# Graph attention on one core: two of eight heads transposed on VectorE instead of TensorE, and regrouped by transfers

### What does this kernel compute?

```python
b, n, d = x.shape
q = (x @ Wq.T + bq).reshape(b, n, H, DK).transpose(0, 2, 1, 3)
k = (x @ Wk.T + bk).reshape(b, n, H, DK).transpose(0, 2, 1, 3)
v = (x @ Wv.T + bv).reshape(b, n, H, DK).transpose(0, 2, 1, 3)
logits = jnp.einsum('bhqd,bhkd->bhqk', q, k) / np.sqrt(DK)
logits = logits + jnp.log(jnp.clip(adj, ADJ_MIN, None))[:, None, :, :]
attn = jax.nn.softmax(logits, axis=-1)
out = jnp.einsum('bhqk,bhkd->bhqd', attn, v)
out = out.transpose(0, 2, 1, 3).reshape(b, n, d)
out = out @ Wo.T + bo
return _layer_norm(x + out, gamma, beta)
```

### Which lines change?

Heads 0 and 4, one of each quad, are transposed on VectorE, in blocks of 32 x 32, straight from the exponentials into one of three SBUF buffers (`turned_probs`). Sixteen transfers per unit, each of 32 partitions by 1 KB, put the 32-row groups in their places in `probs_T`, and the matmuls of these heads read `probs_T` in another order of columns. The other six heads go through TensorE as before. The units of a quad are ordered as four heads for the first tile, then four for the second, so that the turned units are 0, 4, 8 and 12. The product of a quad with the values is done in two blocks of 16 matmuls instead of seven. VectorE now copies four banks per pair (13 before) and ScalarE 20 (19 before). The two halves' buffers `x_hi` and `x_lo` become one pair of buffers, with a wait on the projection; some issues of SyncE move. What is left out below is the ring's bookkeeping, rewritten for units that take no bank, and renamed buffers.

```diff
-LOG_STEPS = (11, 14)
+LOG_STEPS = (10, 14)
...
-PV_STEPS = {1: (0,), 2: (1,), 3: (2,), 4: (3, 4), 5: (5,), 6: (6,), 7: (7,)}
+TURNED_HEADS = (0, 4)
+TURNED_SLOTS = 3
+PV_STEPS = {1: (0, 1, 2, 3), 4: (4, 5, 6, 7), 9: (0, 1, 2, 3), 13: (4, 5, 6, 7)}
 INV_STEP = 5
 OUT_STEP = 10
...
+VECTOR_TAKES_A = (4, 6, 12, 14)
+
+
+def unit(j):
+
+
+    return QH * (j // HALF) + j % QH, j % HALF // QH
+
+
+def turned(j):
+
+    return unit(j)[0] in TURNED_HEADS
...
+def evacuator(item):
+
+    return "vector" if item[0] == "a" and item[1] in VECTOR_TAKES_A else "scalar"
...
+        def in_place(n):
+
+            return 16 * GROUPS * GROUPS * ((n - 1) // TURNED_SLOTS + 1)
+
+        def straight_units(g, j):
+            return (UNITS - QT * len(TURNED_HEADS)) * g + sum(not turned(x) for x in range(j + 1))
+
+        def turned_units(g, j):
+            return QT * len(TURNED_HEADS) * g + sum(turned(x) for x in range(j + 1))
...
+            def regroup(g, j):
+
+                if not turned(j):
+                    return
+                head, t = unit(j)
+                n = turned_units(g, j)
+                if g > 0:
+
+                    sp.wait_ge(pv_done, QUADS * (g - 1) + j // HALF + 1)
+                sp.wait_ge(turned_ready, n)
+                placed = probs_T[j // HALF][:, head % QH].rearrange("p k q -> p (k q)").rearrange(
+                    "p (i t n) -> p i t n", i=GROUPS, t=QT)
+                for i in range(GROUPS):
+                    for gr in range(GROUPS):
+                        sp.dma_start(placed[gr * DK:(gr + 1) * DK, i, t, :],
+                                     turned_probs[(n - 1) % TURNED_SLOTS][i * DK:(i + 1) * DK, gr]
+                                     .rearrange("p k r -> p (k r)")).then_inc(regrouped[(n - 1) % TURNED_SLOTS], 16)
...
+                regroup(g, 0)
+                regroup(g, 2)
                 if last_of_batch and has_next:
 
                     wait_stored(b, (5, 4))
 
-                    sp.wait_ge(scores_ready, UNITS * g + 4)
+                    sp.wait_ge(scores_ready, UNITS * g + 6)
                     load_k(0, b + 1)
+                regroup(g, 4)
                 if has_next:
 
                     sp.wait_ge(scores_ready, UNITS * g + HALF)
                     load_q(0, g + 1)
                     if last_of_batch:
                         load_k(1, b + 1)
-                if not (isinstance(g, int) and g < 2):
+                if g >= 2:
                     store_out(g - 2)
+                regroup(g, 6)
                 if projecting:
                     store_projection(g, b, i, 0)
                 if i == 0 and has_prev:
 
                     sp.wait_ge(pv_done, QUADS * g)
                     load_v(1, b)
-                if last_of_batch and has_next:
-                    sp.wait_ge(scores_ready, UNITS * g + 12)
-                    load_k(2, b + 1)
+                regroup(g, 8)
                 if projecting:
                     store_projection(g, b, i, 1)
+                regroup(g, 10)
                 if has_prev:
 
                     sp.wait_ge(resid_ready, QT * g)
                 sp.dma_start(x_bo[:], x_rows[bass.ds(g * PAIR, PAIR), :]
                              .rearrange("(s p) d -> p s d", p=P)).then_inc(x_loaded, 16)
+                if last_of_batch and has_next:
+                    sp.wait_ge(scores_ready, UNITS * g + 14)
+                    load_k(2, b + 1)
+                regroup(g, 12)
                 if has_next:
 
                     sp.wait_ge(scores_ready, UNITS * g + UNITS)
                     load_q(1, g + 1)
                     if last_of_batch:
                         load_k(3, b + 1)
-                if projecting or i < PPB - 2:
-                    for t in range(QT):
-
-                        sp.wait_ge(log_adj_ready, QT * g + QT + t + 1)
-                        load_adj(t, g + 2)
+                more_adj = projecting or i < PPB - 2
+                if more_adj:
+
+                    sp.wait_ge(log_adj_ready, QT * g + QT + 1)
+                    load_adj(0, g + 2)
+                regroup(g, 14)
+                if more_adj:
+
+                    sp.wait_ge(log_adj_ready, QT * g + QT + 2)
+                    load_adj(1, g + 2)
...
-                if j % 4 == 0:
-
-                    pe.wait_ge(k_loaded[j // 4], 16 * GROUPS * (b + 1))
+                if j % HALF in (0, 2):
+
+                    pe.wait_ge(k_loaded[head // 2], 16 * GROUPS * (b + 1))
...
+                    for j in range(HALF * quad, HALF * quad + HALF):
+                        if turned(j):
+                            n = turned_units(g, j)
+                            pe.wait_ge(regrouped[(n - 1) % TURNED_SLOTS], in_place(n))
...
+                    if quad * QH + hh in TURNED_HEADS:
+
+                        probs = probs_T[quad][:, hh].rearrange("p k q -> p (k q)").rearrange(
+                            "p (i t k r) -> p k t i r", i=GROUPS, t=QT, k=KT)[:, kt]
+                    else:
+                        probs = probs_T[quad][:, hh, kt, :]
                     mm = nc.tensor.matmul(attn[hh * DK:(hh + 1) * DK, 0:PAIR],
                                           v_sb[:, quad, kt, hh * DK:(hh + 1) * DK],
-                                          probs_T[quad][:, hh, kt, :], start=(kt == 0), stop=(kt == KT - 1))
+                                          probs, start=(kt == 0), stop=(kt == KT - 1))
...
+                    if has_cur and not turned(j):
+
                         pe.wait_ge(probs_ready, UNITS * g + j + 1)
-                        free(("a", j))
+                        ring_free(g, ("a", j))
                         transposes(g, j, 0)
 
-                    for kt in PV_STEPS.get(j % HALF, ()):
+                    for kt in PV_STEPS.get(j, ()):
...
+                back_g, back_j = (g, j - LSLOTS) if j >= LSLOTS else (g - 1, j - LSLOTS + UNITS)
+                if back_g >= 0 and turned(back_j):
+
+                    dve.wait_ge(turned_ready, turned_units(back_g, back_j))
...
+            def turn(g, j):
+
+                n = turned_units(g, j)
+                dve.wait_ge(probs_ready, UNITS * g + j + 1)
+                if n > TURNED_SLOTS:
+
+                    dve.wait_ge(regrouped[(n - 1) % TURNED_SLOTS], in_place(n - TURNED_SLOTS))
+                nc.vector.transpose(turned_probs[(n - 1) % TURNED_SLOTS][:].rearrange("p g k r -> p k g r"),
+                                    neg_logits[j % LSLOTS][:].rearrange("p (k g r) -> p k g r", k=KT, g=GROUPS)
+                                    ).then_inc(turned_ready, 1)
...
+                        if turned(j):
+                            turn(g, j)
```

More of the change, by code:

```diff
@@ L57 @@
 assert OUTS_PAIR * PPB == OUTS * HALVES
-RING = 3
[L63 to L76, removed]
@@ L79, in unit @@
[L79 to L100, removed]
+STATS_STEPS = (12, 13)
+VECTOR_TAKES_A = (4, 6, 12, 14)
+def unit(j):
+    return QH * (j // HALF) + j % QH, j % HALF // QH
@@ new lines, in turned, with bank_uses @@
+def turned(j):
+    return unit(j)[0] in TURNED_HEADS
+RING = 3
+def bank_uses(g):
+    has_prev, has_cur, projecting = g > 0, g < PAIRS, g < PAIRS - PPB
+    order = []
+    for j in range(UNITS):
+        if has_cur and not turned(j):
+            order.append(("a", j))
+        if j == INV_STEP and has_prev:
+            order.append(("inv", 1))
+        if j == HALF + INV_STEP and has_cur:
+            order.append(("inv", 0))
+        if j - OUT_STEP in range(QT) and has_prev:
+            order.append(("out", j - OUT_STEP))
+        if j in PROJ_STEPS and projecting:
+            order.append(("proj", PROJ_STEPS.index(j)))
+        if has_cur and not turned(j):
+            order.append(("b", j))
+    return order
@@ new lines, in evacuator, with evacuated @@
+def evacuator(item):
+    return "vector" if item[0] == "a" and item[1] in VECTOR_TAKES_A else "scalar"
+RING_ORDER = [(g, item) for g in range(PAIRS + 1) for item in bank_uses(g)]
+PLACE = {entry: n for n, entry in enumerate(RING_ORDER)}
+EVACS = {"vector": [0], "scalar": [0]}
+for _g, _item in RING_ORDER:
+    for _engine, _counts in EVACS.items():
+        _counts.append(_counts[-1] + (_item[0] in "ab" and evacuator(_item) == _engine))
+def evacuated(g, item, engine):
+    return EVACS[engine][PLACE[g, item] + 1]
@@ L103, in graph_attention, with bank_of @@
+def bank_of(g, item):
+    return PLACE[g, item] % RING
 def graph_attention(nc, x, xT, adj, wqT, wkT, wvT, woT, bq, bk, bv, bo, gamma, beta, out):
@@ L137, in graph_attention @@
         x_raw = sb("x_raw", [P, DC, TOK])
-        x_hi = [sb(f"x_hi{h}", [P, DC, TOK], F32R) for h in range(HALVES)]
-        x_lo = [sb(f"x_lo{h}", [P, DC, TOK], F32R) for h in range(HALVES)]
+        x_hi = sb("x_hi", [P, DC, TOK], F32R)
+        x_lo = sb("x_lo", [P, DC, TOK], F32R)
+        turned_probs = [sb(f"turned_probs{s}", [P, GROUPS, KT, DK]) for s in range(TURNED_SLOTS)]
         proj_out = [sb(f"proj_out{s}", [P, 2, TOK], F32R) for s in range(2)]
@@ L161, in graph_attention @@
```

(68 more changed lines are left out.)

31 lines of the change are left out of this document (12 added, 19 removed).

### Where does the old version spend its time?

The page is one execution under the profiler, slowest core; times in us unless marked ns, Lnnn a source line. Parts: engine busy times, 40 slices in busy tenths (PEclk is TensorE's granted clock), DMA queues, the critical chain, the costliest instruction groups (busy, mean ns, idle before and its releaser), DMA issues.

```text
span 1293.8 us, 26904 instructions
## 1 busy us (share of the span) xinstructions
PE 1258.2 (97%) x10368; PEld 881.2 (68%) x10368; DVE 1033.0 (80%) x1876; ACT 1056.8 (82%) x1844; POOL 433.1 (33%) x359
## 2 busy tenths in 40 slices
PE   5899999999999999999999999999999999999996
PEld 5667677666767667667676776767677676666663
DVE  4788888888787888878888788888878888788883
ACT  3788888888888888888888888888888888888983
POOL 1223123443233442243442234432334422334424
PEclk9799999999999999999999999999999999999999
DMA  8833384334742367423663327543366333742210
GB/s 269 235 105 116 112 200 155 115 106 146 209 144 82 123 165 201 132 96 110 183 193 123 107 94 203 163 133 118 101 178 188 115 107 117 194 123 81 83 34 25
DMA packets 119741, 177.39 MB, mean 137 GB/s; under 512 B 10560, under 2 KB 82752, under 8 KB 119616
## 3 DMA queue, kind: packets, MB, share of 16 engines
q1 hardware_dynamic: 119616, 175.68, 46.1%
HBM read 126.36 MB, written 49.28 MB: 136 GB/s over the span
## 4 chain that ended last, share of the span: by engine, by line
PE 94%; DVE 2%; DMA 1%; ACT 1%; SPq 1%; POOL 0%; issue 0%; POOLq 0%; ACTq 0%; DVEq 0%
PE ring L495 37%; PE attn L515 22%; PE score L459 18%; PE ring L402 7%; PE ring L534 5%; PE ring L413 3%; PE ring L525 2%; DVE proj_out L724 1%; ACT proj_out L622 1%; PE proj L402 1%; DMA k_stack<-k_parts 1%; DMA k_parts<-k_out 0%; DMA x_raw<-xT 0%; SPq L252 0%; DVE neg_logits L752 0%
## 5 line engine op out<-in xcount | busy, mean ns | idle before, releaser
L495 PE MATMUL ring<-ident,neg_logits 128*128 128x128 f32 x4096 | 627.0, 277 | 5.8 <-DVE proj_out L724 4.6
L752 DVE CUSTOM_DVE_ANT_0 neg_logits<-score,log_adj 128x1024 f32<-128x1024 f32 x512 | 620.6, 1214 | 10.0 <-PE score L459 8.9
L639 ACT ACTIVATE neg_logits<-neg_logits,neg_max 128x1024 f32<-128x1024 f32 x512 | 591.8, 1156 | 36.4 <-DVE neg_max L752 28.4
L495 PEld LDWEIGHTS ring<-ident,neg_logits 128*128 128x128 f32 x4096 | 483.7, 141 | 202.2 <-issue 70.8
L690 ACT COPY probs_T<-ring 128x512 f32<-128x512 f32 x608 | 344.7, 585 | 116.3 <-PE ring L495 108.6
L807 DVE COPY probs_T<-ring 128x512 f32<-128x512 f32 x416 | 287.3, 691 | 160.5 <-PE ring L495 152.2
L459 PE MATMUL score<-k_stack,q_stack 128*128 128x512 f32 x1024 | 366.4, 439 | 10.1 <-DMA q_stack<-q_parts 8.3
L515 PE MATMUL attn<-probs_T,v_sb 128*32 128x256 f32 x4096 | 312.9, 389 | 0.7 <-ACT probs_T L690 0.7
L853 POOL TENSOR_SCALAR adj_in<-adj_in 128x1024 f32<-128x1024 f32 x64 | 177.2, 2783 | 42.3 <-DMA adj_in<-adj 42.3
L892 POOL TENSOR_TENSOR x_bo<-x_bo,bo_row 128x512 f32<-128x512 f32 x32 | 41.0, 1280 | 411.7 <-DMA x_bo<-x 411.7
L459 PEld LDWEIGHTS score<-k_stack,q_stack 128*128 128x128 f32 x1024 | 155.7, 192 | 13.2 <-issue 8.9
(11 more groups left out here) (56 smaller groups left out, 757.7 us busy)
## 6 DMA issues: line engine op xcount, KB each, us to landing
adj_in<-adj SPq DMA_DIRECT2D x64, 512.0 KB, 4.5
k_stack<-k_parts SPq DMA_DIRECT2D x128, 256.0 KB, 5.1
q_stack<-q_parts SPq DMA_DIRECT2D x256, 128.0 KB, 2.9
k_parts<-proj_out SPq DMA_DIRECT2D x28, 512.0 KB, 2.7
q_parts<-proj_out SPq DMA_DIRECT2D x28, 512.0 KB, 2.7
x_raw<-xT SPq DMA_DIRECT2D x16, 512.0 KB, 4.2
x_bo<-x SPq DMA_DIRECT2D x32, 256.0 KB, 2.9
out<-normed SPq DMA_DIRECT2D x32, 256.0 KB, 2.9
```

The source lines that it names most:

```text
L495: mm = nc.tensor.transpose(bank[:, k * P:(k + 1) * P], neg_logits[j % LSLOTS][:, kt * P:(kt + 1) * P], ident[:])
L639: nc.scalar.activation(neg_logits[j % LSLOTS][:], neg_logits[j % LSLOTS][:], ACT.Exp, bias=neg_max[j % LSLOTS][:], scale=-1.0, accum_out=r ...
L752: nc.vector.tensor_tensor_reduce(neg_logits[j % LSLOTS][:], score[j % 2][:], log_adj[t][:], -1.0, NEVER, ALU.add, ALU.min, neg_max[j % LSL ...
```

### What were the times without the change?

| | before |
|---|---|
| time, median of 3 | 1295.81 us (1295.53 to 1296.1) |
| profiled execution | 1295.61 us, span 1293.8 us |
| TensorE busy | 1258.2 us (97%) |
| VectorE busy | 1033.0 us (80%) |
| ScalarE busy | 1056.8 us (82%) |
| GpSimd busy | 433.1 us (33%) |
| transfers | 175.68 MB in 119616 packets, 46.1% of 16 DMA engines |
| mean granted TensorE clock | 0.991 |

### What did the forecast say?

TensorE bounded the kernel before; losing 120 us of transposes gave about 1175 us. SyncE's issuing queue was expected to eat part: 37 us per pair, 2 us less over 32 pairs, 1295 - 64 = about 1230 us, range 1175 to 1310.

### Faster or slower?

The edit cost 39.6% of the run time.

The changed kernel takes 1808.28 us (1805.51 to 1812.86, four runs), the kernel before 1295.67 us beside it: it is 1.396 times as long, with a 95% interval of 1.393 to 1.399. The page after answers to the earlier trace rows; the last line here is from its list of transfers, with the size of each and the median time from issue to landing. SPq is SyncE's issuing, DVE is VectorE, ACT ScalarE, PE TensorE; L319 is line 319 of the kernel. A group's row ends with its busy time in us, the mean ns of one, and the idle time before it with what ended most of it.

A forecast was written before the change was run, and what follows sets the result against it.

The forecast's parts named there:

- the queue was named as the limit: SyncE's issuing queue: 64 regrouping transfers per pair at 0.38 to 0.44 us add 24 to 28 us, expected to eat part of the gain.
- the middle case: SyncE's queue: 37 us per pair, 2 us less than now over 32 pairs, giving about 1230 us.
- The way to the slower side: SyncE's queue: 0.47 us per issue, 4 us adjacency loads, 1 us idle; 40.5 us per pair, about 1345 us; slower 0.17.
- the forecast's sum for the queue: SyncE per pair: 24 to 28 us of regrouping issues beside some 10 to 11 us of others, 35 to 39 us.
- The step that TensorE's loss is the kernel's gain: TensorE's transposes (L495): two heads of eight leave, so 120 us of 479 goes, about 1175 us if nothing else ends later.
- the 35.2 us that the forecast had by TensorE alone: Length of a pair of query tiles if TensorE alone set it, against 39.0 us before.
- the order of the units and the product in two blocks are nearly neutral: Product with the values: it keeps its matmuls and only their grouping moves; no separate time was given.
- ScalarE was said to gain 32 copies: ScalarE's copies: 32 more of 585 ns, 19 us on 1056.8, 92% busy at 1175 us, so some order waits.

### Why was the prediction wrong?

The forecast was 1230 us, between 1175 and 1310, and faster; the kernel takes 1808 us, 40% longer.

**The main cause is the number of transfers that one queue issues.** Each unit of a turned head is regrouped by 16 transfers, 64 per pair of query tiles, all issued by SyncE. An issue takes 0.591 us at the median, and 0.66 us on average from one to the next. Runs that left part of the regrouping out (heads 0 and 4 then come out wrong) tell the count from the bytes. With 16 transfers that carried a quarter of the bytes the kernel took 1825 us. With 4 transfers of the same bytes in all it took 1284 us, with 12 of the 16 full ones 1501 us, and with none 1288 us. The pair of query tiles grew from 38.9 to 54.7 us. Of these 54.7 us SyncE spends 42.5 us on issuing the regrouping, 10.4 us on its other issues, and for only 1.7 us it issues nothing. Whether the same 64 transfers would fit if two engines issued them was not tried.

**The step that failed: the queue was named as the limit, but its term was mis-sized.** The prediction took 0.38 to 0.44 us per issue, 24 to 28 us per pair. It is 0.66 us and 42.5 us. The rows behind the forecast were of other transfers: one of 128 rows of 1 KB from DRAM had taken 0.44 us with its gap, so a transfer of 32 such rows between partitions was thought to be no dearer. It is dearer by half, and no cheaper with 8 rows (0.625 us at the median). The full queue is not what makes it dear: with a quarter of the transfers, and 18 idle us per pair, the median is still 0.590 us. Why this kind of transfer costs more was not found. That adds 14 to 18 us to a pair, on a queue that had 2 us to spare in the middle case. The way to the slower side was described too, at 0.47 us per issue and 1345 us, and was too mild for the same reason; with 1310 us as its upper end, the range did not even hold that.

**The rest of the forecast's sum for the queue was right.** It had 10 to 11 us per pair for the other issues, and 10.4 us were measured. It had no idle time in the middle case and 1 us in the slow one; there are 1.7 us, of which 1.5 come from a wait of some 6.6 us ahead of the values' load at each of the seven changes of graph. With the measured 54.7 us in place of 37, the forecast's own sum gives 1295 + 32 x 15.7 = 1797 us.

**The step that TensorE's loss is the kernel's gain was wrong as well.** The forecast took a quarter of the transposes, 120 us, straight off the time, for 1175 us if the queue did not matter. Without any transfer the kernel took 1288 us, 8 us less than before, though TensorE's busy time was 140 us lower. Of these 140 us, 52 come with the new order and the product in blocks alone, which left the time as it was. The trace of before showed what TensorE waited for, not what stands just behind it. In a turned unit the work moves to VectorE, whose program had the 1.24 us transpose ahead of the logits that the next exponential needs. With some of ScalarE's copies moved to VectorE the kernel without transfers took 1287 us, no change. With the logits made first as well, it took 1222 us, and with the transposes all but removed instead, 1224 us: in the right place the 158 us of transposes on VectorE are free. All these kernels leave the regrouping out, so no run shows a correct kernel that is faster than the one before.

**The rest of the 120 us.** In that 1222 us kernel an ordinary pair takes 35.3 or 35.7 us, close to the 35.2 us that the forecast had by TensorE alone. That is luck in part, for 1.1 us of the fall of 3.9 came with the order and the blocks. Of the 47 us that are missing to 1175, most lies in six of the seven pairs that cross into a new graph. They take 41.3 to 42.5 us, 2.9 us more than before on average, where the forecast needed 3.8 us less (6 x 6.7 = 40 us). There ScalarE waits 29 us in all for the load of the next activations, 2.7 us before. That this load is the cause was read from the trace, not tried. It does not belong to the turned heads: with all eight heads on TensorE and only the order, the blocks and the buffers changed, these pairs took 41.5 to 42.2 us already, and ScalarE waited 18.6 us for that load.

**Right in the number, in part by luck: the order of the units and the product in two blocks are nearly neutral.** With them alone the kernel took 1293.7 us, 0.9984 of the time before. But that is a sum of two effects, ordinary pairs 1.1 us shorter on average and six crossing pairs 2.9 us longer, and it took TensorE's share of the chain from 94% to 56%. The forecast had seen neither.

**Wrong in a detail.** ScalarE was said to gain 32 copies. It gained 96, since two of the four units given to VectorE have nothing to copy. In the changed kernel, where the queue sets the time, ScalarE is 60% busy and this costs nothing.

### What carries over to other kernels?

When a change turns compute into many small transfers on one queue, count the issues per stage, multiply by the time of one, and compare with the length of the stage; the bytes and the busy share of the DMA engines (46% before and after) say nothing of it. If the trace has no transfer of the new kind, its price is unknown: here even the 0.47 us of the forecast's slow side was 0.2 us short, and 64 issues make 12 us of that. Give such a sum a range that holds this, or measure the new kind first. Work moved to an engine off the critical path is free only behind what the others wait for: place it after the instruction that feeds the next stage. To value the time taken off the limiting engine, look for what ends next in the same units, for its share of the chain is only an upper bound. A part that leaves the time unchanged can still have changed what limits it.

### What did the runs show of the hardware?

Issuing a transfer between partitions of SBUF took 0.591 us at the median with 32 rows of 1 KB and 0.625 us with 8. Storing the same buffer to DRAM in four transfers took 0.604 us each at the median, while the query loads from DRAM took 0.432 us in every run. The Trainium skill (DMA: Bandwidth & Descriptors, section Issuing engines are not separate DMA queues) calls the sequencer's time to start a transfer "usually small relative to the DMA itself". The measurement differs here: 0.6 us against a landing of 1.9 us. As the landings overlap and the issues don't, it is the issues that add up.

TensorE's granted clock fell with its waits. This is the changed kernel in two stretches, columns as on the page: length, busy time of each engine, granted clock, DMA share, GB/s.

```profile
949.00:961.00 12.00, 5.72 (x48) 3.24 (x47) 3.28 (x6) 3.44 (x7) 0.00 (x0) 0.72 0.47 141
976.00:987.00 11.00, 3.86 (x34) 1.86 (x35) 4.01 (x8) 2.73 (x5) 6.27 (x7) 0.69 0.45 133
```

A block of 32 matmuls of the product after 6.28 us of idling took 3.58 us (at 956.41), with a granted clock of 0.53 of full speed, nearly all of it the lower level of 1.2 GHz. Where TensorE had been at work the same block took 1.93 us (at 967.12), with a granted clock of 1.00, which is 2.4 GHz. Over the run these matmuls are 340.9 us busy, against 247.3 us in the kernel without transfers. The mean granted clock is 0.838 after and 0.991 before. It came with the waits for transfers and went with them (0.962 without). As only 4% of the chain of waits lies on TensorE in the changed kernel, little of the lost time can hang on its clock.

Stores from SBUF to a scratch in DRAM made SyncE wait 6.9 us on average behind the issue of four of them.
